# Last group's final steps woven into the late part, two buffers for split pieces, softmax in halves, expert norm's factor and offset on VectorE

### What is the reference?

```python
h = patches(x) @ conv_w + conv_b + pos                       # 64 x 25 x 192
# linear attention, 4 query groups x 12 heads of 64
k, v = x @ Wk, x @ Wv                                        # x = ln(h)
q = ln(gelu((x @ Wq[g]) @ Wt[g] + bt[g])) * gt[g] + betat[g]
out = phi(q) @ (phi(k).T @ v) / (phi(q) @ sum(phi(k)) + 1e-6)    # 3072 features
fused = gelu(ln(out @ Wf + bf) * gf + betaf)                 # 768 features
h = h + fused @ Wo + bo
for ffn in (L0, L1):                                         # L0: attention, experts
    x = ln(h); a = ln(x) * g1 + b1
    x = x + softmax(q(a) @ k(a).T / 4) @ v(a) @ Wproj        # 12 heads of 16
    t = ln(x) * ln2_g + ln2_b                                # the expert norm
    w = softmax(top2(t @ gate)); e = the two experts
    h = h + x + sum(w[e] * (gelu(t @ W1[e] + b1[e]) @ W2[e] + b2[e]))
    # between L0 and L1: h = h + causal_attention(ln(h)) @ W_proj + b_proj
```

### What does the change do?

Five things, of which the four engine parts are shown:

- The last group's final steps become a stream T, woven into the merge strings of the late part; they use banks 3, 0 and 1 in place of 5, 6 and 7. Each engine no longer waits for the whole last output at the start of the late part; a job waits for its own group. Loads of the late part's constants are issued during the last pass. Experts 5 to 7 load after the last weight piece; experts 0 to 4, whose memory overlaps that of the final steps, load once all 16 tiles are done.
- `stage` has two buffers, with a semaphore each, so a piece's load no longer waits for the piece before it to be used. The order of pieces moves too: 5 (it was 4) run early in a pass, at chunks 1, 4, 8, 20 and 23.
- The softmax's exponential and its sum, reciprocal and product run on two tiles at a time (it was four).
- The expert norm's multiply by `ln2_g` and add of `ln2_b` move from GpSimd to VectorE.
- All merge strings are new.

```diff
-FIRST_EXPERTS = 4
+FIRST_EXPERTS = 5
+LATE_AT = 6
-        stage = sb("stage", [128, KC * FF // 2], lin)
+        stage = sb("stage", [128, 2, KC * FF // 2], lin)
-        STAGE_AT = [2, 9, 20, 21]
+        STAGE_AT = [1, 4, 8, 20, 23]
+            return EARLY_STAGES + p // 2 if p % 2 and EARLY_STAGES + p // 2 < STAGES else None
...
+        def closing():
+            return [("mean",), ("center",), ("square",), ("var",), ("std",), ("rec",), ("scale",)] \
+                + [("gelu", m) for m in range(WM)] + [("last", t) for t in range(GT)]
...
-            return [("score", v, 0), ("score", v, 1), ("soft", v), ("pT", v, 0), ...
+            return [("score", v, 0), ("score", v, 1), ("soft", v, 0), ("soft", v, 1), ("pT", v, 0), ...
-            pe=("FFFFSSFFFSFSSSSSSSSSFFSSSFSFSSSSFFFFFFBF...
+            pe=("TFFFFTSSFFFSFSSSSSSSSTSTFFSSSFSFSTSSSTFFFFFFBF...
-            act=("FFFFSFSFSSSSFFFSSFSSFFFFBF...
+            act=("FFTFTSFSFSFSSTSTTTTTSSFFSFSFSSFFFFBF...
-            dve=("FFFFFFFSFSSSFSFSSSSSSFSFSSFSFSFSSSFSSSFFFF...
+            dve=("FFFTFFFFSFSSSSFSTSSTSSSFSFSFSSSFSFSFSSSTFSSTTSFTFFFF...
 # SyncE
                 for s in range(EARLY_STAGES):
                     stage_store(i, s)
-                    stage_load(i, s + 1)
+                    stage_load(i, s + 2)
...
+                    if not front and p >= LATE_AT and p - LATE_AT < LATE_LOADS:
+                        late_load(p - LATE_AT)
...
             sp.wait_ge(stage_out, stage_count(GROUPS, 0))
+            sp.wait_ge(wf_used, GROUPS * PIECES)
+            for e in range(FIRST_EXPERTS, E):
+                sp_expert(0, e)
...
+            sp.wait_ge(hid_done, TILES)
             for e in range(FIRST_EXPERTS):
                 sp_expert(0, e)
 # ScalarE
-                act.wait_ge(stage_in, stage_count(i, s + 1))
+                act.wait_ge(stage_in[s % 2], stage_loaded(i, s))
                 if not isinstance(i, int) or i or s:
                     act.wait_ge(stage_out, stage_count(i, s))
...
-            last_tail(tail_act)
-            def soft_act(v):
-                act.wait_ge(s_shift, 2 * v + 2)
-                act.activation(pr[:, :, :, 0:PATCHES], pr[:, :, :, 0:PATCHES], ACT.Exp).then_inc(s_exp, 1)
+            def soft_act(v, u):
+                act.wait_ge(s_shift, 2 * v + u + 1)
+                part = pr[:, 2 * u:2 * u + 2, :, 0:PATCHES]
+                act.activation(part, part, ACT.Exp).then_inc(s_exp, 1)
-            act.wait_ge(hid_done, TILES)
 # VectorE
-            last_tail(tail_dve)
+                if n == 0:
+                    dve.wait_ge(hid_done, GT * (g + 1))
...
-                last.then_inc(m_norm, 1)
+                chain.step(last)
+                chain.wait()
+                chain.step(dve.tensor_tensor(mxn[:, :, :], mxn[:, :, :], ln_rows[:, 0, :].unsqueeze(1).to_broadcast([128, GT, D]), ALU.mult))
+                chain.wait()
+                dve.tensor_tensor(mxn[:, :, :], mxn[:, :, :], ln_rows[:, 1, :].unsqueeze(1).to_broadcast([128, GT, D]), ALU.add)\
+                    .then_inc(m_aff, 1)
 # TensorE
-            last_tail(tail_pe)
-            pe.wait_ge(hid_done, TILES)
             def across_pe(B):
+                if B == 0:
+                    pe.wait_ge(z_added, TILES)
```

More of the change, by code:

```diff
@@ L129, in build @@
         lin = ExitStack()
+        QC = CHUNKS // QUARTERS
         patch_t = sb("patch_t", [128, GT, PK, 128], lin)
+        upos = sb("upos", [128, 2, LG, TOK], lin)
+        uneg = sb("uneg", [128, 2, LG, TOK], lin)
+        scor = sb("scor", [128, 3, 2 * QQ], lin)
+        rec = sb("rec", [128, TOK], lin)
+        wo = sb("wo_sb", [128, WM, D], lin)
+        bob = sb("bob", [128, D], lin)
+        mean768 = sb("mean768_sb", [128, 128], lin)
+        fcol = sb("fcol", [128, 3, WM], lin)
+        feat = sb("feat", [128, CHUNKS, TOK], lin)
+        stage = sb("stage", [128, 2, KC * FF // 2], lin)
+        stage16 = sb("stage16", [128, 2, KC * FF // 2], lin, F16)
+        wf_new = sb("wf_new", [128, SLOTS, QC, 128], lin)
+        wf16 = [sb(f"wf_{part}", [128, SLOTS, QC, 128], lin, F16) for part in ("high", "low")]
         conv_w = sb("conv_w_sb", [128, PK, D], lin)
         posb = sb("posb", [128, D], lin)
-        feat = sb("feat", [128, CHUNKS, TOK], lin)
-        QC = CHUNKS // QUARTERS
         wqt = [sb(f"wqt_{part}", [FC, KC, CHUNKS, 128], lin, F16) for part in ("high", "low")]
-        wf_new = sb("wf_new", [128, SLOTS, QC, 128], lin)
-        wf16 = [sb(f"wf_{part}", [128, SLOTS, QC, 128], lin, F16) for part in ("high", "low")]
         kpos = sb("kpos", [128, GI, 2, PITCH], lin)
         kneg = sb("kneg", [128, GI, 2, PITCH], lin)
-        upos = sb("upos", [128, 2, LG, TOK], lin)
-        uneg = sb("uneg", [128, 2, LG, TOK], lin)
         vblk_or_sq = sb("vblk_or_sq", [128, 2 * TOK], lin)
-        scor = sb("scor", [128, 3, 2 * QQ], lin)
         denb = sb("denb", [128, 2, TOK], lin)
-        rec = sb("rec", [128, TOK], lin)
         gq = sb("gq", [128, 2, TOK], lin)
@@ L189, in build @@
         late = ExitStack()
+        experts = sb("experts", [128, E * EXPERT], late, F16)
+        arrival = [sb(f"arrival{a}", [128, KC * FF], late) for a in range(2)]
+        kexp = sb("kexp", [FC, H, TOK], late)
+        xTa = sb("xTa", [FC, KC, PAD], late)
         xres = sb("xres", [128, RES_GROUPS * GT, D], late)
         mxn = sb("mxn", [128, GT, D], late)
-        experts = sb("experts", [128, E * EXPERT], late, F16)
-        arrival = [sb(f"arrival{a}", [128, KC * FF], late) for a in range(2)]
         qk_b = sb("qk_b", [FC, 2, KC], late)
@@ L315, in build @@
         a2_in = sem("a2_in")
-        stage_in, stage_high, stage_low, stage_out = map(sem, ("stage_in", "stage_high", "stage_low", "stage_out"))
+        stage_in = [sem(f"stage_in{a}") for a in range(2)]
+        stage_high, stage_low, stage_out = map(sem, ("stage_high", "stage_low", "stage_out"))
         expert_in = [sem(f"expert_in{e}") for e in range(E)]
@@ L433, in lin_passes @@
             body(GROUPS - 1, True, False)
-        def last_tail(tail):
-            for c in range(CHUNKS):
-                tail(GROUPS - 1, c)
-        STAGE_AT = [2, 9, 20, 21]
+        LAST_SUMS, LAST_OUT = 3, 0
+        STAGE_AT = [1, 4, 8, 20, 23]
         EARLY_STAGES = len(STAGE_AT)
         def stage_slot(p):
-            return EARLY_STAGES + p // 2 if p % 2 else None
+            return EARLY_STAGES + p // 2 if p % 2 and EARLY_STAGES + p // 2 < STAGES else None
         def stage_piece(s):
@@ L456, in stage_count, with stage_loaded @@
             return i * (16 * sum(STAGE_DMAS)) + 16 * sum(STAGE_DMAS[:s])
+        def stage_loaded(i, s):
+            return i * (8 * sum(STAGE_DMAS)) + 16 * sum(STAGE_DMAS[s % 2:s + 1:2])
         JOB_AT = {job: v for v, job in enumerate(JOBS)}
@@ L522, in build @@
             B=[step for q in range(4) for step in half_blocks(q)],
-            G=[step for u in range(2 * GROUPS) for step in combine(u)])
+            G=[step for u in range(2 * GROUPS) for step in combine(u)],
+            T=closing())
         MERGE = dict(
[L526 to L530, removed]
@@ L542, in build @@
-            sp=("FFFFFBBFBBBBFBBBBBFBBBBBBBBBBBFBBBFBBBFBBBFBBBBBBBFBBBBBBBBBBFFBFBBBFBBBBFBBBBFBBBBFBBBBGBBGBBBBBBBBBBBBBBBBBB"
-                       "GG"),
+            pe=("TFFFFTSSFFFSFSSSSSSSSTSTFFSSSFSFSTSSSTFFFFFFBFBBFBFBBFBBBBSBBSFBBBFBSFSSFSSBBBSBSBBSBSBBSBBBBBBFBBFSBSBBBSBSFS"
+                  "FSSBSBBBBBBBBBBFBBFBBBBBBBBBBBBFBFBBBBFBBBBBBBBBBBFBBBBBBBBBBBBBBBBFBFBBFBBFBBBBSBBBSBFBBBFBFSBFSSBBSBSBBSSBSB"
+                  "SBBBBFBSFBBFBSFSSBBBSBSBBSSBSBSBBBSFBFFSBBSSFSSBBSBBSBSBSBBBSBBBFBBBFSBSBSBSSSFSSFFFFFFFBFBBFBFBBFBBBBSBBBSFBB"
+                  "FBFSBFSSBBBSSBBSSBSBSBBBSBBFBBFSBSSFSSFSSBBBSBSBBSBFBBFBSFSSFSSBBSSBBSBSBBSBBBBBBBBBSFSSFSSBBSSBSFFBBBBBBBFFBB"
+                  "BBBFFFBBBBBBFBBBBBBBBBBBBBBBBBBBBBBBBBBBBBBBBBBBBBBBBBBBBBBBBBBBBBBBBBBBBBBBBBBBBBBBBBBBBBBBBB"),
@@ new lines, in build @@
+            act=("FFTFTSFSFSFSSTSTTTTTSSFFSFSFSSFFFFBFBBFBBBFBBBBBSBFSBBBFSBSFSBBBBSBBBBSBBBBBSFFBBBBSBFBSBBBFSSBBBBBBBBBFFBBBBB"
+                   "BBBFBBBBBBBBFBBBBBBBBBBBBBBBBBBBBBBBBBBBBBBFBBBFBBBBFBBBBBBBSBSFBBBFBSFSBBBBSBBSBBBBBBFSBSFBBBSFSBBBBSBBSBBBBS"
+                   "FSBFBSBBSFSBBBBSBBBBSBBBBSFFBBBSBBSBFSFSFFFFBFBBFBBBFBBBBBBBSFSBBFBSBFSBBBSBBSBBBBSBSFBBBBSFBSSFSBBBBBBSSFBBBF"
+                   "BSSFSBBSBBBBSBBBSBBBBBBBSFFSSBFBSBFBBBBBBFFBFBBBBBBBBBBBFBBBBBBBBBBBBBBBBBBBBBBBBBBBBBBBBBBBBBBBBBBBBBBBBBBBBB"
+                   "BBBBBBBBBBBBBBBBBBBBBBBBBBBB"),
@@ new lines, in build @@
+            dve=("FFFTFFFFSFSSSSFSTSSTSSSFSFSFSSSFSFSFSSSTFSSTTSFTFFFFFFFFFFFFFFSFSSSSSFSSFSSSSFSFSSSSFFSFSSSSFSSFFFFFFFFGGGGFFF"
+                   "GGGGFFFFSFSSSSFSFSSSSSSFFFSSSSSFSFSSSSSSFFSFSSSSFSSSFSSSSFSFSSSSFSSFSSFSSFGSFGFGGFFGFFGFGGFFFFFFFFSFSSSSFSFSSS"
+                   "SSSFFSFSSSSSSSFSSFSSFFSFSSSSSFSSSSSFSFSFSSSSSSFSFSSSFFSFFFFFFFFGGGGGGGGGGGGGGGG"),
```

(102 more changed lines are left out.)

74 lines of the change are left out of this document (23 added, 51 removed).

### What did one profiled run look like?

One profiled execution on the slowest core, in us unless ns is written; L12 is line 12 of the kernel. 1 busy time (PEld: TensorE's weight loads), 2 busy tenths in 40 slices (PEclk: granted clock), 3 DMA queues, 4 the chain that ended last, 5 costly groups with the idle time before them and its releaser, 6 DMA issues.

```text
span 1960.1 us, 39866 instructions
## 1 busy us (share of the span) xinstructions
PE 1661.3 (85%) x14852; PEld 1169.8 (60%) x14852; DVE 1050.2 (54%) x2041; ACT 977.2 (50%) x2084; POOL 473.4 (24%) x506
## 2 busy tenths in 40 slices
PE   6979998899979899898997575699889957998693
PEld 6637653467534675445753444588767855877672
DVE  4448643676535774456832266475257765776201
ACT  3468545685356763467732121365345634655341
POOL 0101100011000210001100111445543444454854
PEclk9979998999989999898998675699889977999797
DMA  6410262101631006400065600011120261001312
GB/s 218 135 33 2 66 209 79 37 2 43 207 105 37 2 10 206 137 25 13 2 180 153 171 1 16 17 34 38 50 53 18 72 185 37 22 18 42 84 38 59
DMA packets 78955, 139.99 MB, mean 71 GB/s; under 512 B 10824, under 2 KB 46096, under 8 KB 78512
## 3 DMA queue, kind: packets, MB, share of 16 engines
q1 hardware_dynamic: 70896, 120.56, 20.7%
q0 software_dynamic: 6912, 14.16, 3.2%
q10 hardware_dynamic: 960, 2.69, 0.5%
HBM read 105.82 MB, written 31.56 MB: 70 GB/s over the span
## 4 chain that ended last, share of the span: by engine, by line
PE 53%; DVE 11%; issue 11%; DMA 10%; ACT 8%; POOL 4%; SPq 3%; POOLq 0%; ACTq 0%; DVEq 0%
PE bank L1876 7%; PE psum_s L1888 5%; DMA stage<-w 5%; PE bank L1595 4%; PE psum_s L1605 4%; DMA stage<-b 3%; PE psum_o L1789 3%; PE psum_s L1637 2%; PE psum_o L1697 2%; DVE stage L1070 2%; PE psum_o L1656 2%; PE psum_s L1729 2%; POOL yg L795 2%; PE psum_o L1778 2%; PE bank L1671 2%
## 5 line engine op out<-in xcount | busy, mean ns | idle before, releaser
L1876 PE MATMUL bank<-xb,experts 96*128 96x128 f16 (+1 forms) x2880 | 219.5, 227 | 1.6 <-ACT arrival L1052 1.1
L782 POOL TENSOR_TENSOR arrival<-arrival 128x384 f16<-128x384 f32 x160 | 150.6, 949 | 263.6 <-ACT arrival L1052 263.0
L1876 PEld LDWEIGHTS bank<-xb,experts 96*128 (+3 forms) x2880 | 189.2, 100 | 27.9 <-issue 9.9
L1888 PE MATMUL psum_s<-experts,arrival 128*128 (+1 forms) x1440 | 142.0, 255 | 10.2 <-POOL arrival L782 8.0
L1581 PE MATMUL bank<-feat,wf_high 128*128 128x400 f16 x576 | 144.6, 333 | 0.0
L1581 PE MATMUL psum_s<-feat,wf_high 128*128 128x400 f16 x576 | 144.5, 332 | 0.0
L1188 DVE RECIPROCAL rec<-denb 128x200 f32<-128x200 f32 x96 | 133.7, 1393 | 12.1 <-ACT denb L899 12.1
L726 POOL TENSOR_TENSOR scor<-scor,rec 128x200 f32<-128x200 f32 x96 | 58.5, 610 | 334.5 <-DVE rec L1188 334.5
L816 ACT ACTIVATE stage<-stage 97x768 f16<-97x768 f32 (+1 forms) x64 | 48.6, 759 | 175.4 <-DMA stage<-w 110.5
L1888 PEld LDWEIGHTS psum_s<-experts,arrival 128*128 128x128 f16 x1440 | 119.7, 101 | 26.2 <-issue 14.8
L1050 ACT ACTIVATE arrival<-bank 128x384 f16<-128x384 f32 x160 | 79.0, 494 | 106.1 <-PE bank L1876 82.9
(11 more groups left out here) (266 smaller groups left out, 3866.6 us busy)
## 6 DMA issues: line engine op xcount, KB each, us to landing
wf_new<-wf SPq DMA_DIRECT2D x96, 384.0 KB, 4.2
stage<-w SPq DMA_DIRECT2D x64, 288.0 KB
split_w<-stage SPq DMA_DIRECT2D x64, 288.0 KB
experts<-split_w SPq DMA_DIRECT2D x32, 576.0 KB
sorted_y<-arrival SPq DMA_DIRECT2D x80, 96.0 KB
patch_t<-patches SPq DMA_DIRECT2D x16, 384.0 KB, 4.0
token_x<-rows_or_spots SPq DMA_DIRECT2D x8, 384.0 KB, 2.6
feat<-wqT ACTq DMA_DIRECT2D x2, 1152.0 KB, 14.8
```

The source lines that it names most:

```text
L782: pool.tensor_tensor(he[B % 2][1][:, 3 * j:3 * j + 3, :], geluf[j].rearrange("p (m n) -> p m n", n=128), he[B % 2][0][:, 3 * j:3 * j + 3, ...
L1876: last = pe.matmul(PB[j][:, 128 * m:128 * m + 128], experts[0:FC + k, weight_cols(B, at, 128)], xb[B % 2][0:FC + k, KC * x + k, :], start= ...
L1888: last = pe.matmul(PB[2][:, 0:D], he[B % 2][x][:, m, :], experts[:, weight_cols(B, at, D)], start=(m == 0 and r == 0), stop=(m == FM - 1 a ...
```

### What were the times without the change?

| | |
|---|---|
| median of 3 runs | 1960.8 us (1959.88 to 1964.26) |
| profiled execution, its own time | 1962.0 us |
| profiled execution, span | 1960.1 us |
| mean granted TensorE clock | 0.906 of full speed |
| busy in the span | TensorE 1661.3 us (85%), VectorE 1050.2, ScalarE 977.2, GpSimd 473.4 |
| chain that ended last | TensorE 53%, VectorE 11%, issue 11%, DMA 10%, ScalarE 8%, GpSimd 4%, queue of SyncE 3% |
| largest DMA shares of that chain | stage<-w 5%, stage<-b 3% |

### What did the forecast say?

The prediction took chains of short steps, not TensorE's throughput, as the bound where the change acts. It summed 36 + 9 + 14 + 8 = 67 us off 1960.8, or 1894, and forecast 1900 us, range 1866 to 1930.

### Did it help?

New time over old: 0.9489, so faster.

| | before | after |
|---|---|---|
| median | 1962.5 us (4 runs) | 1863.4 us (4 runs, 1857.0 to 1868.4) |
| ratio | | 0.9489 [0.9446, 0.9531] |
| profiled execution, span | 1960.1 us | 1857.8 us |
| mean granted TensorE clock | 0.906 | 0.937 |
| TensorE / VectorE / ScalarE / GpSimd busy | 1661.3 / 1050.2 / 977.2 / 473.4 | 1612.2 / 1068.3 / 988.6 / 441.9 |

What follows compares the result with a forecast made beforehand.

Steps and rivals of the forecast that it cites:

- Two buffers: Split pieces in the passes: the load leaves the chain load, ScalarE, VectorE, issue; 9 and 14 us gained.
- counting a third: At the passes' start: of TensorE's 43.7 us wait for gq, 14 us gained, since each piece's store must still land.
- Weaving: Last group's final steps fill gaps in the late part: 48.5 us less 12 for delayed jobs, about 36 us gained.
- the held-back loads: Five expert loads come only after the late last tile, so the first expert block starts some 15 us later.
- The expert norm: Factor and offset leave GpSimd, where TensorE waited 19.8 us for them; VectorE's own work is delayed; 8 us gained.
- Softmax in halves: In the softmax: a shorter hand-over but added instructions, counted as nothing.
- The strongest way to slower: In-order VectorE stalls on woven steps, last tile ends near 1230 us, giving 1975 us; chance of slower 0.04.

### Why was the prediction right in direction and too small?

The forecast was faster, 1900 us with 1866 to 1930; measured were 1863.4 us. The main cause of the measured gain is the splitting of the expert weights in the passes: with one load at a time and the pieces in their old places the kernel took 0.9768 of the kernel before instead of 0.9489, so these two alone carry 2.8 of the 5.1%, about 55 us (50 between the profiles). The step of the prediction that failed is its term for just this: it priced the two buffers by TensorE's waits for ScalarE, and only partly, at 23 us, and gave the new places of the pieces nothing.

Between the profiles the 102 us divide into 50 for the splitting (34 up to the last fusing matmul, 16 from there to the first expert block), 26 for all else in that second stretch, and 26 behind the first block. The prediction's sum had 23 for the buffers, 36 for weaving and 8 for the expert norm, 67 us, of which it took 6 off again for gains that turn into other waits.

- **Two buffers: the mechanism was right, the term was mis-sized, 23 us for some 50.** The prediction took TensorE's waits for ScalarE, 43.7 us for gq at the start of the passes and 9.2 us for the last output, and counted a third of the first and all of the second. The wait for gq fell by 25 us, not 14; and the waits were not the whole cost, as the passes gained 34 us. TensorE's clock sank with the waits: in the 30 us behind the third pass it ran 79 matmuls before, at a clock of 0.83, and 110 after, at 1.00. The ground given for counting a third, that each piece's store must still land, did not hold: ScalarE's wait for its pieces fell from 179.6 us (with the two parts undone) to 19.2. What the trace offered and the prediction passed over is that the chain at the end of the last pass consisted of that loop from end to end: 6.7 us for a piece on average, against 6.1 us of TensorE for the two weight pieces beside it, so that what ScalarE was behind could not be made up. Most of the 50 is the buffers': from both undone (1908.6 us) to two loads with the old places (1872.0 us) it is 37 us by the medians and 47 between the profiles, and the new places add 9 or 4, not clear of the noise. With one load at a time the new places do more (1887.4 us).
- **Weaving: 48.5 us of serial steps less 12 gave 36; net, some 26 were gained, the difference of two larger amounts.** From the last fusing matmul to the first expert block the stretch shrank by 42 us, but 16 of these belong to the splitting: with both its parts undone the stretch takes 169.9 us against 153.7. The 26 left hold weaving and whatever else of the change acts there. Without the woven order the stretch takes 179 us, and with it, when the queue of SyncE is freed, 129: weaving is worth 50. The missing term on the gaining side is the clock: the stretch's 630 matmuls kept TensorE busy 104.0 us with the final steps ahead and 82.7 woven. Idle for most of the final steps, TensorE ran the first job's front in the kernel before at a granted clock of 0.56, near its lower level, and at 0.94 in the woven kernel, where it came busy from the fusing matmuls: 72 against 137 matmuls in 30 us. On the losing side stands a new wait. SyncE holds the first rows' store, whose data were ready at 1086 us, behind the wait for the last tile (23 us), behind issuing 15 loads of five experts (10 us), and it then takes 19.5 us to land, at 1138 us; TensorE stands for 25.7 us. With these loads behind the first two stores the kernel took 1836.4 us, 27 less. The prediction named the held-back loads as a way to lose time, but by the experts' coming late; it was the store behind them that came late. By the Trainium skill, "DMA: Bandwidth & Descriptors", section "Queues, rings and completion order", each DMA engine takes a ring's descriptors in their order. The trace agrees, with 19.5 us for a store that takes 2.7 us in the median; no run here separates that order from the mere sharing of the DMA engines with the loads.
- **The expert norm: 8 us counted; put back on GpSimd it cost 18** between the profiles. VectorE does each of the two passes in 0.96 us, GpSimd in 2.44 and 1.80. (The Trainium skill, "GPSIMD Engine Reference", section "Elementwise — side-by-side cycle accounting", gives a ratio of 1.96 for an f32 addition; here it is 1.9, and 2.5 for the multiply.) The prediction priced only TensorE's wait for the result. The other half is what GpSimd does meanwhile: the expert blocks' wait for its share of the gelu was 1.7 us, and 15.4 with the norm back. In the kernel before, though, that wait was 8.0 us and the one for the norm 19.8, together only 9 us more than after, so what the move gained, next to what undoing it in the new order costs, stays open; the 8 may have been about right.
- **Left out: the new order of GpSimd's gathers.** The prediction gave the new merge strings no term. In the kernel before, combining gathers stood ahead of the last half's token gathers; put back there, they cost 20 us behind the last routing, 1879.1 us in all. Of the 26 us gained behind the first block, 14.4 lie behind the last routing, where the gathers are, and 11.5 ahead of it, where the norm put back costs 19. The two do not meet: each costs more when put back alone than the change gained in its stretch, 20 for 14.4 and 19 for 11.5. Why is not shown.
- **Softmax in halves, counted as nothing, was not tried by itself**, nor were the earlier loads of the late part's constants and the merge strings of the other engines.

The strongest way to slower did not come about: the last of the 16 tiles is done at 1108.9 us, not near 1230.

### What carries over to other kernels?

A wait is not the price of what causes it. Follow the loop behind the wait: where its period is no shorter than that of the bound engine beside it (here 6.7 us against 6.1), no delay is made up, and breaking the loop can give back the waits, the backlog and the matmuls that ran at the lower clock. When work is moved in time, look at each in-order queue it passes, the DMA issuer's too: what stood behind the moved work will now wait for it.

### What did the runs show of the hardware?

One indirect gather holds GpSimd for 0.95 us and 0.30 us of idle time, so 1.25 us each in a row. A DMA store of 384 KB that lands in 2.7 us took 19.5 us behind five experts' loads on the same queue.
